# Layers of a sandwich kernel: scores inside the up steps, alternating copies and scalings, full array tiles

### What is the reference?

```python
def _layer(x, wqkv, qs, ksc, wo, lg, lb, w1, b1, w2, b2):
    h = shift_token(x)                      # second half of the columns from the token before
    q, k, v = split(h @ wqkv); q, k = rotary_xpos(l2norm(q) * qs, l2norm(k) * ksc)
    o = local_attention(q, k, v)            # softmax over this window and the one before
    x = x + o @ wo
    h = shift_token(x)
    h = (h - mu) / sqrt(var + 1e-05) * lg + lb
    a, g = split(h @ w1 + b1)               # 682 columns each
    return x + (a * gelu(g)) @ w2 + b2
```

### What does the change do?

The first half of the first task's scores goes behind the fourth up step (m = 3), its second half ahead of the second task's scores. In `weigh_pair` VectorE alternates a copy of the first task with a scaling of the second, and adds the down products behind both. The last up step is one product of 128 columns from a padded copy of w1 (`w1_last`, 42 columns, then zeros, for each half) in place of two of 42 columns; the down product takes 128 rows in the last step, with zeros in `w2` and `act_t` behind row 42; the second shift matmul takes all 128 rows in place of rows 96 to 127. GpSimd sets the zeros, and two small DMAs a layer load `w1_last`.

```diff
                 pool.wait_ge(s_ready, (2 * n + 1) * TILES + WEIGHTS_AT)
+                if n % 2 == 1:
+                    lw = lws[n // 2]
+                    nc.gpsimd.memset(lw.w1_last[:], 0.0).then_inc(padded, 1)
+                    nc.gpsimd.memset(lw.w2[:, FC - 1, :], 0.0).then_inc(padded, 1)
+                    pool.wait_ge(padded, n + 1)
                 load(pool, weights)
...
+        for c in range(CH):
+            sp.dma_start(self.w1_last[:, c, :, 0:F_ROWS[-1]],
+                         src["w1"][c * P:(c + 1) * P].rearrange("p (n k) -> p n k", n=2)[:, :, (FC - 1) * P:]
+                         ).then_inc(loaded, 16)
...
-                    mm = nc.tensor.matmul(to, shift[EDGE:P, 1], x_mid[(t - 1) % X_BUFS][EDGE:P, P:D],
-                                          start=False, stop=True)
+                    mm = nc.tensor.matmul(to, shift[:, 1], x_mid[(t - 1) % X_BUFS][:, P:D], start=False, stop=True)
...
-                order = [(n, c) for n in range(2) for c in range(CH)]
-                if F_ROWS[m] <= P // 2:
-
-                    order.sort(key=lambda which: which[1])
                 for lw, cols in parts:
-                    for n, c in order:
+                    if m == FC - 1:
+
+                        for c in range(CH):
+                            mm = nc.tensor.matmul(bank_up[i % 2][:, cols],
+                                                  lw.w1_last[:, c].rearrange("p n k -> p (n k)"), hn_t[:, c, cols],
+                                                  start=(c == 0), stop=(c == CH - 1))
+                        continue
+                    for n, c in [(n, c) for n in range(2) for c in range(CH)]:
...
-                    mm = nc.tensor.matmul(down_bank(t), act_t[0:F_ROWS[m], m, b * P:(b + 1) * P],
-                                          w2[0:F_ROWS[m], m, :], start=(m == 0), stop=(m == FC - 1))
+                    mm = nc.tensor.matmul(down_bank(t), act_t[:, m, b * P:(b + 1) * P], w2[:, m, :],
+                                          start=(m == 0), stop=(m == FC - 1))
...
-                for b in range(2):
-                    for m in range(b * FC // 2, (b + 1) * FC // 2):
-                        up(p, m)
-                    for t in tasks[b:b + 1]:
-                        turn_qk(t)
+                first, second = tasks
+                for m in range(FC // 2):
+                    up(p, m)
+                turn_qk(first)
+                up(p, FC // 2)
+                make_scores(first, 0)
+                for m in range(FC // 2 + 1, FC):
+                    up(p, m)
+                turn_qk(second)
+                make_scores(first, 1)
                 for part in range(2):
-                    for t in tasks:
-                        make_scores(t, part)
+                    make_scores(second, part)
...
             def weigh_pair(tasks, feed, p):
-                for t in tasks:
-                    if is_second(t):
-                        for u in feed:
-                            add_down(u)
-                    scale_probs(t)
-                    if not is_second(t):
-                        copy_probs_t(t)
+                first, second = tasks
+                scale_probs(first)
+                for n in range(HC):
+                    copy_pair_t(first, n)
+                    scale_pair(second, n)
+                for u in feed:
+                    add_down(u)
...
-                for m in range(3, FC):
+                gated(p, FC // 2)
+                for t in first:
+                    mask_scores(t, 0)
+                for m in range(FC // 2 + 1, FC):
                     gated(p, m)
-                for part in range(2):
-                    for t in tasks:
-                        mask_scores(t, part)
-                        if part == 1:
-                            shift_scores(t)
+                for t in first:
+                    mask_scores(t, 1)
+                    shift_scores(t)
+                for t in second:
+                    mask_scores(t, 0)
+                    mask_scores(t, 1)
+                    shift_scores(t)
```

More of the change, by code:

```diff
@@ L143, in attention @@
         row_loaded = nc.alloc_semaphore(name="row_loaded")
-        pool_set = nc.alloc_semaphore(name="pool_set")
+        pool_set, padded = nc.alloc_semaphore(name="pool_set"), nc.alloc_semaphore(name="padded")
         x_loaded = [nc.alloc_semaphore(name=f"x_loaded{g}") for g in range(GROUPS)]
@@ L864 @@
 TINY = 1e-24
-EDGE = 96
 class LayerWeights:
     ATTENTION = 16 * (2 + 2 * 3 + 1)
-    FEED_FORWARD = 16 * (3 + 2 * CH + 2 * FC)
+    FEED_FORWARD = 16 * (3 + 3 * CH + 2 * FC)
     def __init__(self, nc, ctx, l, wqkv, q_scale, k_scale, wo, ln_g, ln_b, w1, b1, w2, b2):
@@ L885, in __init__ @@
         self.w1 = sb("w1_sb", [P, CH, 2 * HID])
+        self.w1_last = sb("w1_last", [P, CH, 2, P // 2])
         self.b1_col = sb("b1_col", [P, 2, FC])
@@ L1149, in layers @@
         at_ps, at_sb, mixed = ([sem(f"{name}{g}") for g in range(MIXES)] for name in ("at_ps", "at_sb", "mixed"))
-        pad_set = sem("pad_set")
+        pad_set, act_padded = sem("pad_set"), sem("act_padded")
         mix_step = [sem(f"mix_step{g}") for g in range(MIXES)]
@@ L1291, in _ @@
                 mix_deviation(2, n)
+            pool.wait_ge(entered[MIXES - 1], MIX_TILES)
+            nc.gpsimd.memset(act_t[:, FC - 1, :], 0.0).then_inc(act_padded, 1)
             for t in pair_tasks(0):
@@ L1739, in gated @@
                 gelu_done.wait(dve, p, i + 1)
+                if (p, m) == (1, FC - 1):
+                    dve.wait_ge(act_padded, 1)
                 for lw, cols in parts:
@@ L1811, in shift_scores, with copy_pair_t, scale_pair @@
                                                ALU.mult).then_inc(s_bias_ready[b].sem, 1)
-            def copy_probs_t(t):
[L1814 to L1818, removed]
+            def copy_pair_t(t, n):
+                b = t % 2
+                pt_ps[b].wait(dve, t, n + 1)
+                nc.vector.tensor_copy(probs_t[b][:, 4 * n:4 * n + 4],
+                                      pt_bank(b, n)[:].rearrange("p (x q) -> p x q", q=P)).then_inc(pt_sb[b].sem, 1)
+            def copy_probs_t(t):
+                for n in range(HC):
+                    copy_pair_t(t, n)
+            def scale_pair(t, g):
+                b, heads = t % 2, range(2 * g, 2 * g + 2)
+                exped[b].wait(dve, t, heads[-1] + 1)
+                nc.vector.reciprocal(recip[b][:, heads[0]:heads[-1] + 1], w_sum[b][:, heads[0]:heads[-1] + 1]
+                                     ).then_inc(recip_ready[b].sem, 1)
+                recip_ready[b].wait(dve, t, g + 1)
+                for h in heads:
+                    nc.vector.tensor_scalar(scores[b][:, h], scores[b][:, h], recip[b][:, h:h + 1], None,
+                                            ALU.mult).then_inc(scaled[b].sem, 1)
             def scale_probs(t):
-                b = t % 2
                 for g in range(HC):
[L1823 to L1830, removed]
+                    scale_pair(t, g)
             def add_heads(t):
```

### What did one profiled run look like?

The page is one execution under the profiler, slowest core; times in us unless marked ns, Lnnn a source line. Parts: engine busy times, 40 slices in busy tenths (PEclk is TensorE's granted clock), DMA queues, the critical chain, the costliest instruction groups (busy, mean ns, idle before and its releaser), DMA issues. The chain is left out here.

```text
span 653.9 us, 15643 instructions; the slowest of 8 cores (640.0 to 653.9 us)
## 1 busy us (share of the span) xinstructions
PE 578.8 (89%) x6366; PEld 348.9 (53%) x6366; DVE 479.8 (73%) x1150; ACT 371.6 (57%) x697; POOL 154.2 (24%) x169
## 2 busy tenths in 40 slices
PE   2988899899949999999997494799999999999885
PEld 1534444355525555555543343657757768757664
DVE  5657898699939999999940899557657667567735
ACT  2752466577727777777786043554754754754631
POOL 3665003023200500000000252062072072072011
PEclk9979999899969999999998798699999999999988
DMA  7593215424281340110001400000000000000000
GB/s 234 151 156 105 69 35 101 81 42 158 80 133 27 102 105 25 45 36 4 2 3 27 135 0 1 1 2 0 2 1 1 1 1 1 1 2 1 1 10 33
DMA packets 24936, 31.28 MB, mean 48 GB/s; under 512 B 6468, under 2 KB 21668, under 8 KB 24864
## 3 DMA queue, kind: packets, MB, share of 16 engines
q1 hardware_dynamic: 20848, 21.28, 12.9%
q0 software_dynamic: 3296, 8.93, 6.6%
q10 hardware_dynamic: 720, 0.07, 0.1%
HBM read 24.76 MB, written 4.92 MB: 45 GB/s over the span
## 5 line engine op out<-in xcount | busy, mean ns | idle before, releaser
L535 DVE TENSOR_REDUCE max_part<-ps_ring 128x1 f32<-128x512 f32 (+1 forms) x384 | 237.7, 677 | 25.6 <-PE ps_ring L740 23.3
L676 ACT ACTIVATE x_in<-ps_s 128x730 f32<-128x730 f32 x128 | 93.0, 777 | 45.9 <-PE ps_s L783 45.6
L676 ACT ACTIVATE pe_in<-ps_s 128x730 f32<-128x730 f32 x128 | 93.0, 778 | 39.2 <-PE ps_s L783 38.6
L740 PE MATMUL ps_ring<-part 96*32 96x512 bf16 (+1 forms) x768 | 75.4, 392 | 0.4 <-DVE max_part L535 0.4
L783 PE MATMUL ps_s<-part 98*32 98x365 bf16 x1024 | 64.3, 329 | 10.4 <-DMA part<-max_rows 8.3
L740 PE MATMUL ps_ring<-k_stack,q_stack 96*32 96x512 bf16 (+1 forms) x768 | 69.9, 381 | 1.9 <-DVE max_part L535 1.9
L783 PE MATMUL ps_s<-q_stack,k_stack 98*32 98x365 bf16 x1024 | 63.0, 320 | 1.0 <-ACT x_in L676 0.6
L1621 ACT ACTIVATE lscores<-lscores,s_bias,s_scale 128x256 f32<-128x256 f32 x80 | 46.8, 588 | 18.9 <-DVE s_bias L1810 18.9
L1459 PE MATMUL plu<-hn_t,w_sb 128*128 128x128 f32 (+3 forms) x336 | 53.1, 327 | 2.0 <-ACT hn_t L1641 1.2
L800 PE MATMUL ps_o<-pe_in,v_pad 128*32 128x365 f32 x512 | 51.8, 475 | 3.0 <-issue 2.5
L800 PE MATMUL ps_o<-x_in,v_pad 128*32 128x365 f32 x512 | 51.2, 475 | 0.0
(11 more groups left out here) (219 smaller groups left out, 1045.7 us busy)
## 6 DMA issues: line engine op xcount, KB each, us to landing
k_scratch<-part SPq DMA_DIRECT2D x12, 256.0 KB, 4.5
wqkv_sb<-in_L_ffn_wqkv POOLq DMA_DIRECT2D x2, 1536.0 KB, 7.2
w_sb<-in_L_ffn_w POOLq DMA_DIRECT2D x2, 1364.0 KB, 6.4
part<-k_scratch SPq DMA_DIRECT2D x8, 192.0 KB, 3.3
k_stack<-k_scratch SPq DMA_DIRECT2D x7, 192.0 KB, 3.3
w_sb<-in_L_ffn_w POOLq DMA_DIRECT2D x2, 640.0 KB, 5.2
pe_in<-in_const_pe SPq DMA_DIRECT2D x2, 512.0 KB, 7.9
wqkv_sb<-in_x SPq DMA_DIRECT2D x2, 512.0 KB, 9.6
```

The costliest lines, as they stand in the source:

```text
L535: nc.vector.reduce_max(max_part[0:b - a, slot, m:m + 1], use_bank(i)[0:b - a, :], AX_X).then_inc(ring_left, 1)
L676: nc.scalar.activation(probs[step % P_BUFS].rearrange("p (m c) -> p m c", m=2), ps_s[step % S_BUFS][:, :, 0:S_COLS], ACT.Exp, scale=DH1 ** ...
L740: mm = nc.tensor.matmul(use_bank(i)[lo:lo + n_cols, :], q_stack[u][0:PAIR_ROWS, at:at + n_cols], k_stack[u][0:PAIR_ROWS, m * MCOLS:(m + 1) ...
```

### How long did it take before?

| | before |
|---|---|
| median of 2 runs | 654.13 us (652.0 to 656.26) |
| profiled execution, its own time | 655.65 us |
| its span, slowest core / all cores | 653.9 us / 640.0 to 653.9 us |
| TensorE matmul busy | 578.8 us (89%) |
| VectorE busy | 479.8 us (73%) |
| ScalarE busy | 371.6 us (57%) |
| GpSimd busy | 154.2 us (24%) |
| mean granted TensorE clock, slowest core | 0.954 |

### What did the forecast say?

TensorE was taken to set the end in the layer passes, so only its own time or waits count. From 654.1 us, +1 for three alternating passes and -3 for the last pass and tail: about 652 us, 646 to 658 with 8 in 10.

### Faster or slower?

The edit cost 1.3% of the run time.

The changed kernel takes 661.62 us (median of 11 runs, 660.32 to 710.9) against 653.16 us for the kernel before (10 runs). The ratio is 1.0133, with a 95% interval of 1.0105 to 1.0162: slower by about 8.7 us. The forecast was 652 us, with 646 to 658 as its range. Executions in which the cores of a die ran at a lower clock and took longer (710.9 us here) are left out of the ratios, not of the medians.

A forecast was written before the change was run, and what follows sets the result against it.

The forecast's parts named there:

- granted clock for 1.00 throughout: In the layer passes: TensorE sets the end, mostly matmuls, at granted clock 1.00 with only about 1.9 us idle.
- full tiles: Per pass: 1.7 us less, from the down product, the shift, the second half of up steps and the turn behind it.
- order of scores: Four score matmul pairs move into the up phase, making everything behind them about 0.9 us later.
- alternation: In the weighing of the three passes that alternate: +0.7 us a pass, first weighing later, second task winning some back.
- all three: Sum per alternating pass: +0.2 (end of down) + 0.7 (weighing) - 0.6 (shift), near +0.3 us, about 1 us altogether.
- the down product's 0.8 us: In down: 24 records last 5.96 us, as many full ones 5.18, so about 0.8 us goes with the 42-row tiles.
- the earlier exponentials: They start some 1.7 us sooner but gain nothing: TensorE still waits for VectorE's masks before the last scores.
- the start of down: In a pass, the down product starts 1.0 us later and ends about 0.2 us later.
- the two scalings ahead of the third copy: In the weighing: two scalings of 0.72 us on VectorE make the first weighing start about 1.1 us later.
- the second task wins 0.4 us back: In the weighing: the second task's turns no longer wait for scaling and win back about 0.4 us.
- The way to a slower end: First weighing waits for all four copies and scalings: TensorE idle 2 us more each pass, first pair included; near 661 us.
- The last pass and the tail: Behind the alternating passes: they keep the old weighing and gain about 3 us from full tiles.

### Why was the prediction wrong?

The main cause of the outcome is a step that the prediction didn't have: it took TensorE's granted clock for 1.00 throughout, as it is in the passes of the kernel before, and the change makes TensorE wait in a way that lets the clock fall to its lower level in every pass. With eight thrown-away matmuls a pass put into these waits, and nothing else altered, the clock stayed at 1.00 in the first three passes that have both attention and feed-forward part, on all eight cores, and on the slowest core they went from 153.70 to 149.12 us, 4.6 us of the 8.7 that the change lost. The kernel so filled stood at 1.0048 of the kernel before (1.0018 to 1.0077), the changed one at 1.0133. So more than half of the loss is the clock; without it the change would still not be faster.

The rest follows from three parts, each run alone; per pass at full clock (48.34, 48.83 and 48.61 us before). The last row is the changed kernel against the same with its waits filled:

| part | forecast | measured |
|---|---|---|
| full tiles | 1.7 us less | 1.41 us less |
| order of scores | about 1.3 us more | 1.46 us more |
| alternation | 0.7 us more | 1.1 us more |
| all three, waits filled | 0.3 us more | 1.1 us more |
| low clock | none | 1.5 us more |

- That full tiles save TensorE's time was right. The kernel before with them alone had a ratio of 0.984. Of the down product's 0.8 us only 0.6 went (5.96 to 5.38 us at full clock), and the rest is probably the switch from the 64-row scores to full rows, which stays (not shown apart). In the changed kernel the low clock hid this gain wholly: down lasted 6.2 to 6.4 us on the slowest core. The Trainium skill, page "TensorEngine Tiling (Array Packing)", section "Key Properties", says that "Changing tiling mode (not just tile) drains the TensorE"; the trace agrees in that the weight loads paused 0.33 us ahead of each pair of 42-row loads in the kernel before, and ran on without a pause with full tiles.
- That the earlier exponentials bring nothing was right. So was the start of down: forecast 1.0 us later, measured 0.85 in the kernel with the waits filled (29.87 us behind the start of the pass against 29.02). Why the order costs 1.46 us is in what stands ahead of the last scores. They reuse the banks of the second task's first half, and eight heads' masks come between in the new order as in the old one; the new one only puts more ahead of them. Read from the chain of the run with the order alone: four pairs of score matmuls (1.07 us), up steps cut in two (4.65 us in place of 4.45), and between the masks VectorE's small product for `s_bias` (0.17 us). The order also gathers the waits. Before, TensorE was idle 0.70 and 0.24 us between score groups (the clock stayed); in the changed kernel it is idle 2.24 us at once.
- That the two scalings ahead of the third copy delay the first weighing by 1.1 us was right (with the alternation alone it started 4.1 us behind the end of down, against 3.0). That the second task wins 0.4 us back was the mis-sized term: between the two weighings 4.71 us passed in the changed kernel and 4.77 before, since ScalarE's copies of the second task took over the pace from VectorE's scalings. With the idle stretches that it makes in the weighing, the alternation alone had a ratio of 1.0086.
- The way to a slower end that the prediction named, that the first weighing waits for all four copies and scalings, didn't happen: it started behind the third copy. That its 661 us was met is luck, since the cause is another.
- The last pass and the tail were forecast to gain about 3 us from full tiles, and the new order, which the last pass has too, was put at nothing there. The change gained 0.8 us. The stretch behind the three passes has two lengths in some of the kernels, with and without a low stretch of the clock in its middle. The lines below give the length and, third from the end, the granted clock. In the kernel before, the one core without it (core 1) and the slowest of the seven with it (core 6):

```profile
569.10:647.50 78.40, 66.14 (x405) 48.62 (x402) 47.42 (x148) 35.66 (x85) 20.46 (x20) 0.97 0.03 9
573.87:653.90 80.03, 67.79 (x405) 50.07 (x402) 47.40 (x148) 35.67 (x85) 20.48 (x20) 0.95 0.03 9
```

  In the changed kernel with its waits filled, the slowest of four cores without it (core 3), and one of the four with it (core 5):

```profile
577.02:654.60 77.58, 65.29 (x402) 51.01 (x400) 47.33 (x148) 35.78 (x85) 20.36 (x20) 0.98 0.03 10
571.38:650.60 79.22, 66.93 (x402) 52.49 (x400) 47.31 (x148) 35.63 (x85) 20.37 (x20) 0.95 0.03 9
```

  Like with like, the filled kernel gains 0.8 us (78.40 to 77.58, 80.03 to 79.22). Full tiles alone gain 2.2 (78.40 to 76.17), and the order of scores takes 1.4 back (with the order alone a core without such a stretch took 79.84 us). The changed kernel has its low stretch behind the last scores, on all eight cores.
- The forecast counted three passes that alternate and left out the first pair, which does too: from its first score matmul to the next pass, 34.2 us on the slowest core against 33.7.

The Trainium skill, page "TensorE: Matmul & The Clock Gate", section "A second HAM failure mode: psum-queue depth-cycling", describes a kernel in which short idle spells between groups of matmuls, frequent enough, swing the clock between its levels. With the alternation alone the trace agrees: waits of 0.44, 0.70 and 0.70 us, and then the clock at 0.51 for 3.40 us.

What stays open: in which passes the clock falls when only one kind of wait is there follows no rule that these runs show. Of 24 passes (the first three on each core) it fell in 14 with the order alone, in the third pass on all eight cores; with the alternation alone it fell in 10. Nor do they show why it falls behind the three passes on seven cores of the kernel before and on four with the waits filled.

### What carries over to other kernels?

A wait of TensorE can cost twice: by its own length and, where the idle time gathers, by half speed for the matmuls behind it (here 1.5 us a pass). So when a reordering leaves TensorE's total work alone, look at where its idle time gathers. Real work that depends on neither side of a wait, such as a part of the down product, would be a better filling than the thrown-away matmuls used here; that wasn't tried. And before moving work ahead on one engine, count what still stands between it and the next use of its buffer on the engine that sets the end: if that count stays, as with the eight masks here, the move brings only its delay.

### What did the runs show of the hardware?

- TensorE's granted clock fell behind 2.24 us of idle in a stretch of 2.90 us, though TensorE was busy without a gap for the 6.5 us ahead of that stretch (451.00 to 457.50 us, clock 1.00), and stayed at 0.51 for 3.15 us of unbroken work.
- A matmul whose product nobody reads was worth its time: eight of them a pass, with 1.9 us more of busy time in all, made a pass 1.5 us shorter.
- The clock fell in some passes and not in others with the same instructions: with the order of scores changed alone, the second pass took 50.30 us on one core and 51.93 on another.
- Even the kernel before isn't free of it: behind the three passes, seven of eight cores had a low stretch that made the rest 1.6 us longer (80.03 against 78.40 us).
- Matmuls of 42 or 32 rows among full ones cost more than full ones with zeros: without them the down product of two tasks fell from 5.96 to 5.38 us, and the second matmul of a shift, two records, from 0.41 to 0.22 us.
